# Attention and mixture of experts: a unit's loads in five transfers, and zero products in TensorE's waits

**Profiler page.** The page is one execution under the profiler, slowest core; times in us unless marked ns, Lnnn a source line. Parts: engine busy times, 40 slices in busy tenths (PEclk is TensorE's granted clock), DMA queues, the critical chain, the costliest instruction groups (busy, mean ns, idle before and its releaser), DMA issues.

```text
span 354.2 us, 12203 instructions
## 1 busy us (share of the span) xinstructions
PE 291.8 (82%) x4429; PEld 244.4 (69%) x4429; DVE 272.6 (77%) x749; ACT 234.9 (66%) x480; POOL 195.2 (55%) x302
## 2 busy tenths in 40 slices
PE   7677785977968687775799889999999979799970
PEld 5356574755747375564679779999899979699930
DVE  5789988897989899799577587897678646476682
ACT  3586887868778795870365957667677756477720
POOL 5801107574676767487458676777645554245540
PEclk9899899896999999695559999999999999899996
DMA  7404040512305040011033322455987962533748
GB/s 247 158 2 151 3 152 1 182 32 74 138 11 187 18 141 29 17 47 32 33 68 70 78 62 62 108 146 137 217 235 252 219 165 34 68 61 113 260 159 290
DMA packets 47721, 39.44 MB, mean 111 GB/s; under 512 B 32550, under 2 KB 39084, under 8 KB 47664
## 3 DMA queue, kind: packets, MB, share of 16 engines
q1 hardware_dynamic: 42480, 28.62, 28.8%
q0 software_dynamic: 4320, 8.47, 8.6%
q10 hardware_dynamic: 864, 1.57, 1.2%
HBM read 15.16 MB, written 12.21 MB: 77 GB/s over the span
## 4 chain that ended last, share of the span: by engine, by line
PE 43%; DVE 27%; ACT 10%; issue 9%; DMA 5%; POOL 4%; SPq 1%; POOLq 0%; ACTq 0%; DVEq 0%
DVE Pm L1025 5%; PE scores L1373 4%; PE bank L1518 4%; PE scores L1519 4%; PE scores L1520 4%; PE scores L1518 4%; PE bank L1519 4%; PE bank L1520 4%; PE bank L1540 3%; PE bank L1547 3%; PE bank L1539 3%; ACT xhat L741 3%; PE bank L1348 2%; DVE Vexp L997 2%; PE bank L1344 2%
## 5 line engine op out<-in xcount | busy, mean ns | idle before, releaser
L602 POOL DMA_INDIRECT by_expert<-token_rows,rows_to x64 | 65.9, 1030 | 32.8 <-issue 17.2
L721 POOL DMA_INDIRECT by_token<-y_sb,row_meta x55 | 56.5, 1028 | 44.7 <-ACT y_sb L890 31.9
L1278 DVE SCALAR_TENSOR_TENSOR hid<-scores,silu 128x512 f32<-128x512 f32 x71 | 48.4, 690 | 36.4 <-PE scores L1520 29.4
L899 ACT ACTIVATE silu<-bank 128x512 f32<-128x512 f32 x71 | 41.9, 595 | 26.3 <-PE bank L1520 22.6
L906 ACT ACTIVATE hid_hi<-hid 128x512 f16<-128x512 f32 x71 | 44.4, 628 | 19.7 <-DVE hid L1278 19.4
L1284 DVE TENSOR_TENSOR Kexp<-hid,hid_hi 128x512 f16<-128x512 f32 x71 | 50.0, 714 | 8.9 <-ACT hid_hi L906 6.3
L1373 PE MATMUL scores<-qT,Kexp 32*128 32x128 f32 (+1 forms) x1024 | 41.4, 305 | 17.8 <-DVE Pm L1025 14.9
L1373 PEld LDWEIGHTS scores<-qT,Kexp 32*128 32x128 f32 x1024 | 36.7, 213 | 26.7 <-DVE Pm L1025 22.1
L1025 DVE TENSOR_TENSOR Pm<-scores,causal 128x512 f32<-128x512 f32 x64 | 41.1, 684 | 7.5 <-ACT Pm L801 7.1
L1389 PE MATMUL bank<-Pm,Vexp 128*32 128x64 f32 (+1 forms) x1024 | 31.7, 272 | 5.4 <-DVE Pm L1025 5.4
L801 ACT ACTIVATE Pm<-scores 128x512 f32<-128x512 f32 x32 | 18.8, 587 | 24.2 <-PE scores L1373 24.2
(11 more groups left out here) (389 smaller groups left out, 774.7 us busy)
## 6 DMA issues: line engine op xcount, KB each, us to landing
w_raw<-in_w_pack_dram SPq DMA_DIRECT2D x8, 768.0 KB
x_all<-in_x_tok_dram SPq DMA_DIRECT2D x8, 256.0 KB, 5.2
cT<-in_ctx_t_dram SPq DMA_DIRECT2D x8, 256.0 KB
out_dram<-x_all ACTq DMA_DIRECT2D x6, 256.0 KB, 5.4
by_expert<-pad_row SPq DMA_DIRECT2D x9, 130.0 KB
by_expert<-token_rows,rows_to POOLq DMA_INDIRECT x64
token_rows<-by_token SPq DMA_DIRECT2D x2, 512.0 KB, 4.5
by_token<-y_sb,row_meta POOLq DMA_INDIRECT x55
```

The lines of the kernel that those rows point to most:

```text
L602: pool.indirect_dma_start(by_expert, bass.IndirectOffsetOnAxis(ap=rows_to[u % 2][:, s, b:b + 1], axis=0), token_rows[u % 2][:, b, s, :], N ...
L721: pool.indirect_dma_start(by_token, bass.IndirectOffsetOnAxis(ap=number, axis=0), y_sb[:, k, s, :], None, bounds_check=NT * TOP - 1, oob_i ...
L1278: dve.scalar_tensor_tensor(hid[:, slot, :], bank[2 + slot], 1.0 / WSCALE, silu[:, slot, :], ALU.mult, ALU.mult).then_inc(hid_done, 1)
```

**Starting point.**

- median of 3 runs: 353.02 us (351.54 to 356.79)
- the profiled execution: 355.98 us, span 354.2 us
- TensorE busy: 291.8 us (82%)
- VectorE busy: 272.6 us (77%)
- ScalarE busy: 234.9 us (66%)
- GpSimd busy: 195.2 us (55%)
- chain that ended last: TensorE 43%, VectorE 27%, ScalarE 10%
- granted clock, 82 to 101 us: 0.82
- granted clock, 101 to 139 us: 1.00
- granted clock, 139 to 158 us: 0.82
- granted clock, 177 to 186 us: 0.57
- granted clock, 186 to 300 us: 1.00
- 32 score products (L1373) at 77.85 us, at 144.22 us: 1.12 us, 1.98 us

**Computes.**

```python
def reference(x, ctx, ...):
    x = x + attention(layernorm(x), ctx, ctx)
    x = x + moe(layernorm(x))
    return x

# attention, 16 heads of width 8
qp, kp = elu(q) + 1, elu(k) + 1
out[t] = sum over s <= t of (qp[t] . kp[s]) v[s]
out = (out / cumsum(qp)).reshape(N, L, D) @ Wo + bo

# mixture: top 2 of 8 experts per token, inner width 512
bids = sigmoid(x @ conf_w.T + conf_b) * wealth
weights = softmax(top_k(bids, 2))
y = sum over the 2 experts of weights * ((silu(x @ gate.T) * (x @ up.T)) @ down.T)
```

**Change tried.** SyncE issues a unit's loads as five transfers of 256 KB (tokens, context, and the three weight matrices each by itself, with a semaphore of its own) and places them between steps of the unit in front. TensorE gets products of a zero matrix with a matrix of ones, 512 columns each in bf16, into bank 6: in attention units 1 to 6, 4 behind the output projection, 3 behind the first values and 4 behind the transposes of the next unit; in unit 7, 12, 5 and 8 at such places. Those that begin a bank write zeros before its values; the others add zero to it. GpSimd makes the zero matrix. `full_rows` shares the memory of `passed_by`, which makes room for it.

```diff
-            def load_w(u, par):
-                if not (isinstance(u, int) and u < 2):
+            def load_w(u, m):
+
+                if u >= 2:
                     sp.wait_ge(wlo_done, 3 * (u - 1))
-                sp.dma_start(w_raw[par][:], w_pack[bass.ds(u, 1), :, :].rearrange("o p (m i) -> p (o m) i", m=3)).then_inc(w_loaded[par], 16)
+                sp.dma_start(w_raw[u % 2][:, m, :], w_pack[u, :, m * I:(m + 1) * I]).then_inc(w_loaded[u % 2][m], 16)
...
-            load_w(0, 0)
-            load_unit(1, 1)
-            load_w(1, 1)
-            for u in range(2, UNITS):
-                load_unit(u, u % 2)
-                load_w(u, u % 2)
+            for m in range(3):
+                load_w(0, m)
+            load_x(1)
+            load_ctx(1)
+            for u in range(UNITS - 1):
+                if u + 2 < UNITS:
+                    load_ctx(u + 2)
+                    sp.wait_ge(scores_ps, UB * u + 2)
+                    load_x(u + 2)
+                sp.wait_ge(av_done, UB * u + 1)
+                load_w(u + 1, 0)
+                sp.wait_ge(scores_ps, UB * u + 3)
+                load_w(u + 1, 1)
+                sp.wait_ge(av_done, UB * u + 2)
+                load_w(u + 1, 2)
...
-                act.wait_ge(w_loaded[par], 16 * (u // 2) + 16)
+                act.wait_ge(w_loaded[par][m], 16 * (u // 2) + 16)
...
+            def zeros(n, begin):
+
+                for _ in range(n):
+                    pe.matmul(bank[6].rearrange("p (b t) -> p b t", b=UB), zero_b[:], ones_b[:].unsqueeze(1).to_broadcast([P, UB, P]),
+                              start=begin, stop=True, skip_group_check=True)
+
             def body(u, par):
                 if last(u):
                     full_count()
                 if not first(u):
                     tail_out(u - 1)
+                if last(u):
+                    zeros(12, True)
+                if not first(u) and not last(u):
+                    zeros(4, True)
                 if not last(u):
                     front_project_k(u + 1, 1 - par)
                 if first(u):
                     front_values(1, 1)
                 scores(u, par, 1)
                 values(u, par, 0)
+                if not first(u) and not last(u):
+                    zeros(3, False)
+                if last(u):
+                    zeros(5, False)
                 if not last(u):
                     front_transpose_x(u + 1)
+                if not first(u) and not last(u):
+                    zeros(4, False)
                 scores(u, par, 2)
                 if not last(u):
                     front_project_q(u + 1)
+                if last(u):
+                    zeros(8, False)
                 if not first(u):
                     tail_x2(u - 1, 1 - par)
```

More of the change, by code:

```diff
@@ L141, in attention_moe_kernel @@
         ones_b = sb("ones_b", [P, P], BF16)
+        zero_b = sb("zero_b", [P, P], BF16)
         region = sb("region", [P, E])
@@ L159, in attention_moe_kernel @@
         full_passed = sb("full_passed", [1, FULL, E])
-        full_rows = sb("full_rows", [1, FULL, E])
         full_row = sb("full_row", [1, FULL])
@@ L177, in attention_moe_kernel @@
         passed_by = sb("passed_by", [1, LATER, SEGS])
+        full_rows = passed_by[:].rearrange("p t s -> p (t s)")[:, 0:FULL * E].rearrange("p (t e) -> p t e", t=FULL)
         tile_row = sb("tile_row", [1, LATER])
@@ L264, in attention_moe_kernel @@
         ctx_loaded = [sem(f"ctx_loaded{i}") for i in range(2)]
-        w_loaded = [sem(f"w_loaded{i}") for i in range(2)]
+        w_loaded = [[sem(f"w_loaded{i}_{m}") for m in range(3)] for i in range(2)]
         stats1_done = sem("stats1_done")
@@ L365, in attention_moe_kernel @@
         N_EARLY = 13
-        N_MADE = 34
+        N_MADE = 35
         def units(engine, body):
@@ L440, in _, with load_x @@
         def _(sp):
-            def load_unit(u, par):
-                if not (isinstance(u, int) and u < 2):
-                    sp.wait_ge(x_loaded[par], 16 * ((u - par) // 2) if isinstance(u, int) else 16 * (u // 2))
-                sp.dma_start(x_all[:, bass.ds(u * UB, UB), :], x_tok[:, bass.ds(u * UB, UB), :]).then_inc(x_loaded[par], 16)
-                if not (isinstance(u, int) and u < 2):
+            def load_x(u):
+                if u >= 2:
+                    sp.wait_ge(x_loaded[u % 2], 16 * (u // 2))
+                sp.dma_start(x_all[:, bass.ds(u * UB, UB), :], x_tok[:, bass.ds(u * UB, UB), :]).then_inc(x_loaded[u % 2], 16)
@@ L447, in load_unit, with load_ctx @@
+            def load_ctx(u):
+                if u >= 2:
                     sp.wait_ge(v_ps, u - 1)
-                    sp.wait_ge(k_ps, u - 1)
-                sp.dma_start(cT[par][:], ctx_t[:, bass.ds(u * NCH, NCH), :]).then_inc(ctx_loaded[par], 16)
-            def load_w(u, par):
-                if not (isinstance(u, int) and u < 2):
+                    sp.wait_ge(k_ps, u)
+                sp.dma_start(cT[u % 2][:], ctx_t[:, bass.ds(u * NCH, NCH), :]).then_inc(ctx_loaded[u % 2], 16)
+            def load_w(u, m):
+                if u >= 2:
@@ L453, in load_w @@
                     sp.wait_ge(wlo_done, 3 * (u - 1))
-                sp.dma_start(w_raw[par][:], w_pack[bass.ds(u, 1), :, :].rearrange("o p (m i) -> p (o m) i", m=3)).then_inc(w_loaded[par], 16)
-            load_unit(0, 0)
+                sp.dma_start(w_raw[u % 2][:, m, :], w_pack[u, :, m * I:(m + 1) * I]).then_inc(w_loaded[u % 2][m], 16)
+            load_x(0)
+            load_ctx(0)
             sp.dma_start(qk_s[:], qk_pack).then_inc(qk_loaded, 16)
             sp.dma_start(vo_s[:], vo_pack).then_inc(const_loaded, 16)
-            load_w(0, 0)
@@ L659, in _ @@
             made(pool.memset(ones_b[:], 1.0))
+            made(pool.memset(zero_b[:], 0.0))
             made(pool.affine_select(earlier[:], ones_b[:], [[1, P]], ALU.is_gt, 0.0, base=0, channel_multiplier=-1))
@@ L1113, in full_tiles @@
                 full_entry(dve.tensor_tensor(full_passed[:], full_no[:].unsqueeze(2).to_broadcast(each_full), full_to[:].unsqueeze(1).to_broadcast(each_full), ALU.is_ge))
-                full_entry(dve.tensor_tensor(full_rows[:], full_passed[:], full_step[:].unsqueeze(1).to_broadcast(each_full), ALU.mult))
-                full_entry(dve.tensor_reduce(full_row[:], full_rows[:], AX_X, ALU.add))
+                full_entry(dve.tensor_tensor(full_rows, full_passed[:], full_step[:].unsqueeze(1).to_broadcast(each_full), ALU.mult))
+                full_entry(dve.tensor_reduce(full_row[:], full_rows, AX_X, ALU.add))
                 full_entry(dve.scalar_tensor_tensor(row_at[:, 0:FULL], full_no[:], float(P), full_row[:], ALU.mult, ALU.add))
```

**Forecast.** Attention was taken as paced by a VectorE, ScalarE and TensorE chain, slowed by clock dips. Dips of 6.5, 4.5 to 5 and 1.7 us took the profiled 356 us to 343; 8 us off the 353.0 median gave 345, range 341 to 351.

**Outcome.** New time over old: 0.9724, so faster.

The changed kernel takes 344.74 us (median of 4 runs, 343.81 to 345.14) against 353.82 us before (4 runs): ratio 0.9724, 95% interval 0.9679 to 0.977. The profiled execution took 345.12 us, with a span of 343.3 us against 354.2 us. An execution well above the fastest of its kernel counts as slow; the ratios leave it out, the medians do not, and the profiled execution of the kernel before was such a one (355.98 us), so the distances between the two traces add up to 10.9 us and not to the 9.1 us of the medians.

The account below looks back on a forecast made before the run.

Parts of the forecast that it names:

- The dips in the units: Attention units 1, 2, 3 and 6: clock dips cost about 1, 1, 2.4 and 2.2 us, some 6.5 us together.
- The last unit and the first tile: End of attention: half clock costs 4.5 to 5 us over the last unit's products, 1.7 us more in the first expert tile.
- another 1.7: First expert tile: 1.7 us lost to the low clock until it recovers at 184.8 us.
- The sum: Whole kernel: full clock throughout would make the profiled 356 us 343; 8 us taken off the 353.0 us median.
- a discount of 5 us: Whole kernel: only 8 us taken off the median, as ordinary runs probably dip less and some dips may survive.
- The zeros' own cost: TensorE's waits: four zeros take 0.85 us inside 1.34, twelve 2.6 inside 3.12; nearly nothing at full clock.
- The path to a slower kernel: Units 3, 6 and last: dips stay, zeros overrun waits by about 1, 1 and 4 us, 359 us; slower by over 2% 0.05.
- The loads: Attention units' weight transfers: smaller ones move no wait on the chain, worth 0 to 1 us.

**Why the prediction was right, point by point.**

The main cause of the gain, 9.1 us at first and 7.7 and 8.1 us when it was timed again on other chips, is the clock: zero products keep TensorE busy in its waits, and it is granted 2.4 GHz where it had fallen to 1.2. With the zeros and the old loads the kernel took 346.7 and, timed again, 345.4 us, against 344.7 for both parts together and 353 before. With the new loads and no zeros it took 354.6 us. With zero products of 8 columns and not 512, the same in number and place, it took 351.7 us and the dips were back. This is not the luck of single traces: the mean granted clock of a whole execution was 0.911 to 0.937 in 44 executions of the kernel before, 0.914 to 0.934 in ten with the narrow zeros, and 0.961 to 0.977 in all 24 with the zeros of the change, with old or new loads.

The Trainium skill states on its page "TensorE: Matmul & The Clock Gate", in "What's actually happening", that the clock of TensorE is set by how busy the engine has been recently. This case agrees: over the last unit 0.58 became 0.97 when 25 zero products were put into it.

**The dips in the units.** The prediction priced them at 2.4 us for unit 3, about 2.2 for unit 6 and about 1 each for units 1 and 2. A unit is measured from one write of `Vexp`, which VectorE makes once in each, to the next. Units 1 to 5 together took 103.7 us before and 98.9 us after: 4.7 us, just the 2.4 + 1 + 1 and a little. This term was right. Unit 6 gave less: from its `Vexp` write to the first product of unit 7 it took 157.09 - 137.57 = 19.5 us and now takes 152.01 - 133.81 = 18.2, so 1.3 and not 2.2 us. The clock falls again at about 149 us, behind two waits of 0.96 and 1.03 us that got no zeros; when zeros were put there too, this dip was gone and the unit took 17.2 us.

**The last unit and the first tile.** The prediction expected 4.5 to 5 us and another 1.7. From the first product of unit 7 to the first expert tile it was 181.23 - 157.09 = 24.1 us and is 173.28 - 152.01 = 21.3: 2.9 us. This is the mis-sized term. It took TensorE's own durations for the whole length of the stretch; but once TensorE was faster, the tile's rows were not there, and it waited 2.02 us for the transfer of rows that GpSimd scatters one every 1.3 us or so (165.10 and 166.36 us). Without the 1.8 us that this wait is longer than the idle time before, the unit would have given 4.6 us (an estimate from these rows), inside the 4.5 to 5. The wait stood in no row of before, since TensorE came later than the rows (0.26 us of idle time before the tile, and not for a transfer). The clock was 1.00 in the wait and fell behind the tile's first products, to 0.54 from 173.28 to 177 us, so the first tile was at half speed as before, and the 1.7 us were not gained there.

**What came back behind.** The first tile begins 181.23 - 173.28 = 7.9 us sooner, but the tile at 211.51 us before begins at 201.68, so 9.8 us sooner: the waits of 0.82 us for ScalarE and 0.80 us for VectorE in the first tiles are gone, most likely because those engines caught up while TensorE waited for rows. In the four traces in which TensorE waits 1.9 to 2.1 us for the rows, neither wait is longer than 0.42 us; in the seven in which the first tile begins without waiting for rows, both are there with 0.79 us or more; with waits of 1.5 to 1.7 us it is mixed. So too with more zeros before the first tile and its products at full speed (0.97 and 0.79 us): the end of its first part lay 2.0 us ahead of the changed kernel, the tile at 201 us only 0.4. In this stage, where three engines follow each other, a gain on one of them is kept only up to what the others allow.

**The sum.** The prediction added up 13 us from the profiled execution and took 8 us off the median, because it held that ordinary runs dip less than the profiled one and that some dips would stay. Between the traces it is 10.9 us: 4.7 in units 1 to 5, 1.3 in unit 6, 2.9 in the last, 1.9 in the first tiles and 1.1 behind them, less 1.0 lost ahead of unit 1, where the clock was lower than before (0.86 against 0.93 from 0 to 25 us). The medians moved by 9.1 us (353.82 to 344.74), by 7.7 and 8.1 when timed again. So errors cancel. The end of attention was priced 3 to 4 us and unit 6 0.9 us too high; against that stand 3.0 us behind attention that the sum did not have, and a discount of 5 us where the medians and the traces differ by 1.8. That 345 came within 0.3 us is luck. Of the two reasons for the discount one was right: dips stayed at the end of unit 6 and in the first tile. The other does not hold as given: 44 other executions of the kernel before had a mean clock of 0.923, the profiled one 0.920, so they hardly dipped less. Why the profiled one was 2 to 3 us longer than the median is open.

**The zeros' own cost.** "Nearly nothing" at full clock is right for the numbers chosen: four take 1.03 us in a wait of 1.34 and leave 0.48, and a unit takes 19.7 to 19.9 us with its 11 zeros where units 4 and 5 before, at full clock and without any, took 19.8. It is right only for these. With every group twice as long, at the same clock (0.966 to 0.979), the kernel took 352.5 us, so 91 further zeros cost 7 to 8 us, as much as the clock had given. The path to a slower kernel, that zeros overrun the waits, was thus real in its price but not in its condition, that the dips stay: the clock did respond.

**The loads.** The prediction gave them 0 to 1 us. With the zeros in place, new against old loads made 344.7 against 345.4 us, with equal ratios to the kernel before; without zeros, the new loads were slower than the kernel before by 0.5% (0.14 to 0.91%). They carry no measurable part of the gain. The weights landed in time either way: in neither trace does the idle time of ScalarE, which reads them, name their transfer between 20 and 185 us.

**Not additive.** Zeros in units 1 to 6 alone took 347.5 us, those of the last unit alone 346.1 us. One by one they are worth 5.4 and 6.8 us, together 7.7 to 9.1. The traces say in part why: each kernel also gained where it has no zeros. Units 1 to 5 took 103.7 us before, 99.0 us with their zeros, and 101.3 us without them, with those of the last unit alone, because there only unit 3 dipped and not units 1 and 2 as well. The stretch from there to the first expert tile took 43.7 us before, 39.5 with all zeros as with those of the last unit alone, and 41.6 us without these. In that kernel the last unit was 1.3 us shorter than before at a lower clock (22.8 us at 0.50 against 24.1 at 0.58), for a reason that the runs do not show; it did not wait for rows. The scattered rows hold the first tile only where the last unit runs at full clock. Whether sooner rows would help is not shown: letting GpSimd scatter without pauses in unit 6 moved neither the last scatter before the tile (166.40 against 166.36 us) nor the time (345.1 against 345.3 us).

**What to carry to other kernels.**

Where TensorE waits in short pieces for other engines and its granted clock shows dips, fill the waits with products that change nothing, and size each group from the idle time in the trace at full clock: what fitted was free here, and twice as much lost the whole gain. Price a clock gain only up to the next engine or transfer, and look for the one that is not in the trace yet because TensorE always came later (here the rows of the first expert tile). A dip that is removed ahead of a stage bound by several engines can be worth nothing: take its zeros out again if the time does not move.

**What the runs showed of the hardware.**

Where the clock falls is not fixed by the instructions alone. Units 4 and 5 of the kernel before ran at 1.00 with the same instructions and the same waits with which units 3 and 6 fell to half. The changed kernel, profiled again in an execution of 348.32 us, had a dip late in the expert tiles (0.75 from 274 to 285 us) that its other two traces, of 345.12 and 344.72 us, do not have:

```profile
PEclk9989999999999999989989999999999969999996
```

With no effective zeros, three kernels had different dips: units 1 to 5 took 103.7 us in the kernel before, 101.7 us with the new loads alone (136.43 - 34.70) and 102.7 us with narrow zeros (136.89 - 34.20), while the trace of the changed kernel had 98.9. And a dip can move: when zeros had removed the one at 149 to 153 us, another stood at 161 to 164 us, in a stretch whose own instructions were the same as in the changed kernel.
